# Loading the second tile of the first x in two halves of its columns, with statistics of each half

**Profiler page.** How to read it: one execution, slowest core, us unless ns; L and a number is a source line. 1 busy time by engine, 2 the same in 40 slices (tenths; PEclk the granted TensorE clock), 3 DMA queues, 4 the chain that set the end, 5 groups by cost and what they waited for, 6 DMA issues and landing times.

```text
span 339.4 us, 10990 instructions; the slowest of 8 cores (338.6 to 339.4 us)
## 1 busy us (share of the span) xinstructions
PE 332.8 (98%) x4527; PEld 304.7 (90%) x4527; DVE 245.2 (72%) x699; ACT 222.3 (66%) x582; POOL 180.7 (53%) x214
## 2 busy tenths in 40 slices
PE   7999999999999999999999999999999999999996
PEld 7999999999889889999889989898989998999885
DVE  3697878788679665888469785698758763668663
ACT  3778777677877476674766658674766756775340
POOL 2273856766497427373294724765254642874340
PEclk9999999999999999999999999999999999999999
DMA  7949400000001040000340013300240001000103
GB/s 169 283 142 263 141 3 2 2 2 4 2 2 33 2 127 2 2 3 6 46 136 4 2 24 53 115 2 3 30 99 3 2 23 44 3 2 0 64 0 126
DMA packets 24010, 16.71 MB, mean 49 GB/s; under 512 B 13708, under 2 KB 18328, under 8 KB 23960
## 3 DMA queue, kind: packets, MB, share of 16 engines
q1 hardware_dynamic: 23800, 15.48, 16.4%
q0 software_dynamic: 160, 0.52, 0.9%
HBM read 10.23 MB, written 4.19 MB: 43 GB/s over the span
## 4 chain that ended last, share of the span: by engine, by line
PE 89%; DVE 3%; POOL 2%; ACT 2%; issue 2%; DMA 1%; SPq 0%; POOLq 0%; DVEq 0%; ACTq 0%
PE dense L911 36%; PE dense L855 24%; PE probT L1016 9%; PE score L997 7%; PE probT L979 4%; PE dense L1138 2%; PE dense L926 1%; DMA xr<-x 1%; PE score L1138 1%; PE dense L1155 1%; PE probT L834 1%; PE dense L1035 1%; POOL prob L398 1%; DVE pT_lo L594 1%; PE score L834 0%
## 5 line engine op out<-in xcount | busy, mean ns | idle before, releaser
L398 POOL TENSOR_TENSOR prob<-prob,rtotal 128x512 f32<-128x512 f32 x64 | 65.8, 1041 | 71.4 <-DVE rtotal L667 71.4
L548 ACT ACTIVATE prob<-logit,low 128x256 f32<-128x256 f32 x128 | 64.2, 503 | 30.5 <-DVE low L719 29.4
L855 PE MATMUL dense<-hT_hi,wq_hi 64*128 64x256 f32 x208 | 57.9, 278 | 0.3 <-DVE qk L637 0.2
L855 PE MATMUL dense<-hT_hi,wk_hi 64*128 64x256 f32 x208 | 57.9, 278 | 0.0
L855 PE MATMUL dense<-hT_hi,wk_lo 64*128 64x256 f32 x208 | 57.9, 278 | 0.0
L855 PE MATMUL dense<-hT_hi,wq_lo 64*128 64x256 f32 x208 | 57.9, 278 | 0.0
L855 PE MATMUL dense<-hT_lo,wq_hi 64*128 64x256 f32 x208 | 57.7, 277 | 0.0
L855 PE MATMUL dense<-hT_lo,wk_hi 64*128 64x256 f32 x208 | 57.7, 277 | 0.0
L685 DVE SCALAR_TENSOR_TENSOR omain<-probT,bias_cols,orest 64x256 f32<-64x256 f32 x64 | 30.6, 478 | 32.1 <-ACT orest L491 30.9
L719 DVE CUSTOM_DVE_ANT_0 logit<-score,mask 128x256 f32<-128x256 f32 x128 | 48.5, 416 | 6.2 <-PE score L997 6.2
L361 POOL TENSOR_TENSOR oT_lo<-omain,oT_hi 128x256 fp32r<-128x256 f32 x32 | 23.6, 738 | 53.8 <-ACT oT_hi L495 53.8
(11 more groups left out here) (201 smaller groups left out, 1082.8 us busy)
## 6 DMA issues: line engine op xcount, KB each, us to landing
xr<-x SPq DMA_DIRECT2D x7, 512.0 KB, 4.2
out<-xr SPq DMA_DIRECT2D x7, 512.0 KB, 2.9
h<-h_blocks SPq DMA_DIRECT2D x48, 32.0 KB, 2.0
stage<-L_gnn_Wq SPq DMA_DIRECT2D x4, 256.0 KB, 6.1
stage<-L_gnn_Wk SPq DMA_DIRECT2D x4, 256.0 KB, 6.3
xr<-L_gnn_Wv SPq DMA_DIRECT2D x2, 512.0 KB, 7.7
stage<-L_gnn_Wo SPq DMA_DIRECT2D x4, 256.0 KB, 4.0
stage<-L_gnn_weight SPq DMA_DIRECT2D x4, 256.0 KB, 8.2
```

The source lines that it names most:

```text
L398: pool.tensor_tensor(prob[:, e, :, :], prob[:, e, :, :], rtotal[:, e * NT:(e + 1) * NT].unsqueeze(2).to_broadcast((P, NT, N)), ALU.mult).t ...
L548: act.activation(prob[:, e, t, :], logit[:, e, t, :], ACT.Exp, bias=low[:, k:k + 1], scale=-1.0, accum_out=total[:, k:k + 1]).then_inc(exp ...
L855: mm = pe.matmul(accs[part][:, 0:N], (wq, wk)[part][s][own, k, cols(c)], hT_of(n // PAIRS)[m][own, k, :], start=(phase == 0 and k == 0 and ...
```

**Old kernel.**

- time, median of 3 (lowest to highest): 342.09 us (342.07 to 343.41)
- the profiled execution's own time: 341.14 us
- its span, slowest core (all cores): 339.4 us (338.6 to 339.4)
- granted TensorE clock: 0.999 to 1.000 of full speed on every core
- PE busy: 332.8 us (98% of the span)
- VectorE, ScalarE, GpSimd busy: 72%, 66%, 53%
- share of the chain that ended last: PE: 89%
- the same: DMA of x into xr: 1%

**Reference program.**

```python
# x (64, 256, 512), adj (256, 256) of zeros and ones, all f32; H = 8 heads of 64
def layernorm(x):                       # eps 1e-5, no scale, no shift
    m = mean(x, -1); v = var(x, -1)
    return (x - m) / sqrt(v + eps)

# layer 0: masked attention over the 256 nodes
h = maximum(layernorm(x), 0)
q, k, v = h @ Wq + bq, h @ Wk + bk, h @ Wv + bv
scores = q k^T / 8 + (1 - adj) * -1e9   # per head
x = x + (softmax(scores) @ v) @ Wo + bo
# layer 1: graph convolution
h = maximum(layernorm(x), 0)
x = x + (adj @ h) @ W1 + b1
```

**Patch.** The load of tile 1 of the first x becomes two loads, columns 0 to 255 and columns 256 to 511, with a semaphore each. VectorE takes the statistics of the first half once it is there, then those of the second half, and aggregates the two sets of six numbers in one instruction, where before one instruction took the statistics of all 512 columns and the aggregation followed. Here N is 256 and D is 512. The rest of the row of loads stands as it was, behind one more issue.

```diff
+        st_halves = sb("st_halves", [P, 2, 6])
...
+        x0_half_loaded, half_ready = sem("x0_half_loaded"), sem("half_ready")
...
             sp.dma_start(xr[:, 0, 0, :], x[0, 0:P, :]).then_inc(x0_first_loaded, 16)
-            sp.dma_start(xr[:, 0, 1, :], x[0, P:N, :]).then_inc(x_loaded[0], 16)
+            sp.dma_start(xr[:, 0, 1, 0:N], x[0, P:N, 0:N]).then_inc(x0_half_loaded, 16)
+            sp.dma_start(xr[:, 0, 1, N:D], x[0, P:N, N:D]).then_inc(x_loaded[0], 16)
             load_w("wq", 0)
...
             mean_variance(st1, stats1, mv1, mv1_ready, 0, [0])
+            dve.wait_ge(x0_half_loaded, 16)
+            dve.bn_stats(st_halves[:, 0, :], xr[:, 0, 1, 0:N]).then_inc(half_ready, 1)
             dve.wait_ge(x_loaded[0], 16)
-            dve.bn_stats(st1[:, 1, :], xr[:, 0, 1, :]).then_inc(stats1, 1)
-            mean_variance(st1, stats1, mv1, mv1_ready, 0, [1])
+            dve.bn_stats(st_halves[:, 1, :], xr[:, 0, 1, N:D]).then_inc(stats1, 1)
+            dve.wait_ge(half_ready, 1)
+            dve.wait_ge(stats1, NT)
+            dve.bn_aggr(mv1[:, 1, :], st_halves[:, :, :]).then_inc(mv1_ready, 1)
             dve.wait_ge(rs1_ready, NT)
             dve.tensor_scalar(h[:, 1, :], xr[:, 0, 1, :], mv1[:, 1, 0:1], rs1[:, 1:2], ALU.subtract, ALU.mult).then_inc(h_ready, NT)
```

**Outcome.** Run time stayed within half a per cent, up by 0.21%.

The changed kernel took 342.45 us (median), the kernel before, run beside it, 341.93 us. The ratio is 1.0021, with a 95% interval of 1.0012 to 1.0029: a loss of about 0.7 us (0.0021 x 342 us) where a gain of 0.1 us had been forecast. The ratio leaves out the slow executions (360.02 us after; 376.77 and 377.48 us before), which the medians hold, so it is not their quotient. The time lies inside the range, which was wide enough for either direction; the direction was wrong.

The account below looks back on a forecast made before the run. TensorE was taken to bound nearly the whole kernel, with the change acting on the wait chain in the first 8 us. Gain 0.3 us less about 0.2 us from 342.09 gave 342.0 us, range 341.3 to 342.7.

Parts of the forecast that it names:

- its load, 4.51 us from issue to landing: In the first 8 us the chain of waits runs through the second tile of x: 4.51 us load, 0.70 us statistics.
- Gain: about 0.3 us: Behind the landing, VectorE needs one 256-column statistics instruction, about 0.35 us in place of 0.70 us.
- the second half to land 0 to 0.4 us late: SyncE issues it some 0.4 us later, but transfers ahead, not its own issue, were expected to set the landing.
- the packets: The second half moves its bytes in rows half as long, named as part of the risk of a later landing.
- the weights: Weight loads behind the second half in SyncE's row come up to 0.4 us later as well.
- has room: The first piece of Wq can come later: ScalarE idles 0.93 us between its high part and the turned tiles.
- has little room: The last load of Wv is already waited for by 0.43 us; its delay may give back 0.1 or 0.2 us.
- The sum: Whole kernel: gain of 0.3 us less about 0.2 us leaves 0.1 us of 342.09, or 0.03%.
- The strongest way to the other side: Landing and all weights delayed by 0.8 us, chain loses about 0.5 us, 342.6 us; slower by over 0.5%: chance 0.03.

**Why the prediction was wrong.**

**The main cause.** The loss comes from the additional load in SyncE's row: the last piece of the second tile is issued 0.45 us later, and VectorE then waits for it in six cores of eight, up to 1.6 us, where it had waited for the tile in one; the tile's normalisation starts at 7.48 us in the mean where it had started at 7.02 us. With the load halved and the statistics left whole, the kernel took 1.0031 of before (1.0016 to 1.0046); with the tile whole and merely put behind a 2 KB load, 1.0017 (1.0008 to 1.0026), which overlaps the 1.0021 (1.0012 to 1.0029) of the full change. Over the profiled executions of the seven kernels in which SyncE issues every load of x, the last piece was waited for in 7 of 24 cores, 0.2 us in the mean, where it stood second in the row, and in 28 of 32 cores, 1.1 us in the mean, where it stood third.

Two things stay open. With the second half issued by ScalarE, no later than the first tile, the loss did not go away (1.0035, 1.0022 to 1.0047): the second tile was no longer waited for, but the first tile's statistics started 0.54 us later. So moving the issue away from SyncE's row only moved the wait, and whether the cut has a price beyond its place in the row is not shown. It is also open how much of the full change's loss goes through the weights, which are issued later too: the slowest core of its profiled execution had its tile in time and waited for them.

**Step: "its load, 4.51 us from issue to landing" bounds the chain.** This failed first, and the rest followed. The row came from core 0, the slowest by 0.2 us, and in that execution was true of that core alone. There VectorE waited 1.4 us for the second tile. In the other seven cores it took the second tile's statistics within 0.2 us of being done with the first's, at 4.26 to 5.12 us, so the tile was there by then. In the executions of two variants that load both tiles as before, four cores and two cores waited for the second tile, up to 1.2 us, so which cores meet a late landing changes from one execution to the next. The end is set by the slowest of eight cores; what seven of them do had to be read too.

**Step: "Gain: about 0.3 us" from halving the statistics behind the landing.** It was mis-sized for core 0, and nothing for the rest. Where the last piece lands late, the way from the start of its statistics to the normalisation fell from 1.92 us (core 0 before, 5.71 to 7.63) to 1.75 or 1.76 us (cores 1 and 4 after, 6.11 to 7.86 and 6.26 to 8.02): 0.17 us at most. The statistics of 256 columns take 0.43 us rather than the assumed 0.35 us, and the aggregation of two sets 0.21 us in place of 0.18 us, and starts 0.10 us behind the statistics' end on core 4, where it had been 0.03 us on core 0. Where the tile lands early, GpSimd is the gate: it must finish the first tile's scale and shift before it turns to the second. Core 7 shows that, GpSimd and the two ends on VectorE, before and then after:

```profile
3.35 0.69 DVE L691 BATCH_NORM_STATS2 st<-xr 128x6 f32<-128x512 f32 x1 [2.23 <-DMA xr<-x]
...
4.99 0.18 DVE L607 BATCH_NORM_AGGREGATE mv<-st 128x2 f32<-128x6 f32 x1
5.33 0.26 POOL L349 TENSOR_SCALAR nm<-mv,rs 128x1 f32<-128x1 f32 x1
5.56 0.19 POOL L341 TENSOR_TENSOR ve<-mv,eps 128x1 f32<-128x1 f32 x1
...
6.49 0.55 DVE L697 TENSOR_SCALAR h<-xr,mv,rs 128x512 f32<-128x512 f32 x1 [1.32 <-POOL rs L343]
```

```profile
3.96 0.69 DVE L694 BATCH_NORM_STATS2 st<-xr 128x6 f32<-128x512 f32 x1 [2.84 <-DMA xr<-x]
...
5.62 0.21 DVE L702 BATCH_NORM_AGGREGATE mv<-st_halves 128x2 f32<-128x12 f32 x1
5.95 0.26 POOL L352 TENSOR_SCALAR nm<-mv,rs 128x1 f32<-128x1 f32 x1
6.17 0.19 POOL L344 TENSOR_TENSOR ve<-mv,eps 128x1 f32<-128x1 f32 x1
...
7.10 0.55 DVE L704 TENSOR_SCALAR h<-xr,mv,rs 128x512 f32<-128x512 f32 x1 [1.27 <-POOL rs L346]
```

From the first tile's arrival to the second's normalisation it is 6.49 - 3.35 = 3.14 us before and 7.10 - 3.96 = 3.14 us after. The tile's aggregation ends (5.17 and 5.83 us) before GpSimd is done with the first tile's shift (5.59 and 6.21 us), so nothing that VectorE saves can show. With the statistics halved and the load left whole, the kernel took 1.0005 of before (0.9994 to 1.0017).

**Step: "the second half to land 0 to 0.4 us late", since earlier transfers and not its own issue set the landing.** Wrong. With the load halved and the statistics whole, all eight cores waited, and the tile was complete at 5.90 us in the mean; before, it was there at 4.81 us in the mean or sooner, so it came at least 1.1 us late. With the tile whole but one issue later, VectorE waited for it in six cores of eight and 0.9 us in the mean, against one core and 0.2 us before. The moved bytes suggest where the time goes. The GB/s of one core in slices of 0.25 us over its first 10 us, core 7 before and core 4 after:

```profile
GB/s 0 0 0 0 0 0 25 156 213 328 361 229 229 406 170 197 258 135 10 6 53 92 199 209 285 326 295 279 227 242 301 203 150 211 309 332 375 250 207 272
```

```profile
GB/s 0 0 0 0 0 0 0 66 115 328 361 369 291 197 164 51 86 107 18 0 84 195 242 160 283 301 168 283 254 246 236 201 268 326 287 305 287 350 262 225
```

Both have a hole at 4.5 to 5.0 us (10 and 6 GB/s; 18 and 0 GB/s). Before, core 7's whole tile was in ahead of it (statistics from 4.26 us). After, core 4's second half was still missing, and landed at 6.24 us, beyond the hole. So a piece that is issued 0.45 us later can land much more than 0.45 us later. Not every core has such a hole: between 3.5 and 6 us a slice below 40 GB/s stands in two of eight cores before and in all eight after, but also in seven of eight with only the first weights issued later, which cost nothing. What makes the hole is not settled by these runs, and that it makes the tile late is an inference from these two cores.

**Step: the packets.** Half rows were named as a part of the risk. They are not the cause: with the tile cut by rows, which keep their 2 KB each, the kernel still took 1.0024 of before (1.0016 to 1.0033). The Trainium skill, "DMA: Bandwidth & Descriptors", Rules for kernel authors, advises against two transfers to disjoint halves of the partitions, since they serialize on the same engines, and for one of 128 partitions. By that rule the two halves bring nothing, and this run agrees with its 1.0024. The column halves with whole statistics brought nothing either (1.0031, 1.0016 to 1.0046).

**Step: the weights.** That the first piece of Wq "has room" was right for the time when only the first pieces of Wq and Wk were issued 0.42 to 0.45 us later (0.9997, 0.9989 to 1.0006), but not for every core: after the full change, the first projection waited for its low part in three cores, up to 0.87 us, against one and 0.23 us before. That the last load of Wv "has little room" and may give back 0.1 or 0.2 us was right in kind and too small for the slowest cores: after the change, TensorE waited for the high part of Wv in four cores, up to 1.0 us, against one core and 0.6 us before. In the mean, the first projection came 0.55 us later, the first turn of the probabilities 0.90 us. How the full change's loss splits between the tile and the weights was not isolated. The tile alone is enough for a loss of this size, though: with the load halved and the statistics whole, and with the halves cut by rows (1.0031 and 1.0024), no core waited for Wq or for the high part of Wv.

**The sum.** The net of 0.1 us took one cost of about 0.2 us, though two had been named, 0 to 0.4 us for the landing and 0.1 or 0.2 us for Wv; with the middle of both nothing would have been left of the gain. It was the difference of a gain that most cores could not have and a cost taken from the issue time alone.

**The strongest way to the other side** (half rows and the later issue delay the landing and the weights, a loss of 0.5 us, 342.6 us) came close to the 342.45 us, by the later issue and without a shown part of the half rows. That the change stays within 0.5% held.

**What to carry to other kernels.**

Before a load on the first path is cut to overlap it with work, count what one more issue does to the last piece: here 0.45 us of issue became up to 1.6 us of waiting in the changed kernel, against at most 0.17 us gained. Read every core's first wait and not only the slowest core's, if possible in several executions, and look whether the engine after the one that is made faster (here GpSimd, still busy with the first tile) is free to take the result.

**What the runs showed of the hardware that was not expected.**

- Moving the second half's issue to ScalarE, at the same 0.73 us as the first tile's, removed every wait for the second tile and made the first tile's statistics start at 4.28 us in the mean instead of 3.74 us (3.61 to 3.82 us in all other variants); the kernel took 1.0035 of before (1.0022 to 1.0047). The Trainium skill, "DMA: Bandwidth & Descriptors", Issuing engines are not separate DMA queues, says that DMAs of several issuers run on the same 16 DMA engines and interleave, and that a second issuer saves only issue time. The trace agrees in so far as the first tile came 0.54 us later beside the second issuer's load.
- With the tile in two loads of 64 rows, each of these issues took 0.57 to 0.59 us, and that of the first piece of Wq behind them as well, where they take 0.41 to 0.43 us in the kernel before, although each moves half the bytes of the whole tile.
- Two statistics instructions of 256 columns, 0.39 to 0.43 us each, cost hardly more than one of 512 columns where their data is there: with only the statistics halved, core 7 took 0.72 us from the start of the first (4.72 us) to the end of the second (5.44 us), against 0.69 us for the whole.
